# Rider heads of the stash laid three rows apart, so that one transfer of twelve rows takes the place of three of four rows

**Profile.** The page is one execution under the profiler, slowest core; times in us unless marked ns, Lnnn a source line. Parts: engine busy times, 40 slices in busy tenths (PEclk is TensorE's granted clock), DMA queues, the critical chain, the costliest instruction groups (busy, mean ns, idle before and its releaser), DMA issues.

```text
span 514.0 us, 6158 instructions; the slowest of 8 cores (505.0 to 514.0 us)
## 1 busy us (share of the span) xinstructions
PE 474.7 (92%) x1882; PEld 263.9 (51%) x1882; DVE 442.3 (86%) x502; ACT 293.4 (57%) x445; POOL 371.0 (72%) x314
## 2 busy tenths in 40 slices
PE   5999888899999999999799985999999999999993
PEld 3856663455454555555455542555556555334452
DVE  4379999999989999999999992999999998955691
ACT  5889977728777746735453406123217533446784
POOL 5267986699789966997688965756568944234886
PEclk9999999999999999999899996999999999855997
DMA  8613265404645141021500351008400000000122
GB/s 185 139 45 108 74 174 152 104 0 78 79 79 124 43 121 28 1 44 24 112 22 1 89 118 35 13 12 123 80 16 27 15 27 25 3 13 0 53 82 68
DMA packets 23528, 32.60 MB, mean 63 GB/s; under 512 B 3336, under 2 KB 22080, under 8 KB 23424
## 3 DMA queue, kind: packets, MB, share of 16 engines
q1 hardware_dynamic: 23496, 32.21, 27.6%
HBM read 11.82 MB, written 9.49 MB: 41 GB/s over the span
## 4 chain that ended last, share of the span: by engine, by line
PE 58%; DVE 10%; issue 10%; POOL 7%; ACT 7%; DMA 4%; SPq 3%; POOLq 0%; DVEq 0%; ACTq 0%
PE acc L1206 24%; PE bc L1188 11%; POOL home L878 4%; PE side L1164 4%; DVE prod L1092 4%; PE acc L1204 3%; PE side L1246 3%; PE bc L1233 3%; DMA stack<-part 2%; DMA tok_in<-in_x 2%; PE side L1137 2%; PE side L1172 2%; ACT home L919 2%; PE side L1243 2%; PE bc L1164 1%
## 5 line engine op out<-in xcount | busy, mean ns | idle before, releaser
L1206 PE MATMUL acc<-prod,wo 128*128 128x392 f32 x522 | 195.1, 496 | 1.0 <-POOL prod L871 1.0
L1092 DVE TENSOR_TENSOR prod<-bc,VAL 128x784 f32<-128x784 f32 x192 | 180.8, 962 | 11.4 <-PE bc L1188 7.9
L871 POOL TENSOR_TENSOR prod<-prod 128x392 f32<-128x392 f32 x123 | 129.0, 1061 | 64.3 <-DVE prod L1092 64.0
L1206 PEld LDWEIGHTS acc<-prod,wo 128*128 128x128 f32 x522 | 96.6, 190 | 59.6 <-issue 11.7
L1188 PE MATMUL bc<-stack,sel 128*128 128x392 f16 x432 | 100.8, 340 | 5.8 <-DVE prod L1092 4.5
L1102 DVE SCALAR_TENSOR_TENSOR strip<-XP,taps,strip 96x448 f32<-96x448 f32 x105 | 71.3, 679 | 18.0 <-ACT strip L993 16.9
L1188 PEld LDWEIGHTS bc<-stack,sel 128*128 128x128 f16 x432 | 40.6, 99 | 71.7 <-issue 31.1
L603 POOL TENSOR_TENSOR part<-att,part 108x1260 f16<-108x1260 f32 (+3 forms) x24 | 60.7, 2547 | 10.7 <-ACT part L625 8.0
L625 ACT ACTIVATE part<-att 108x1260 f16<-108x1260 f32 (+1 forms) x18 | 43.1, 2412 | 27.2 <-DMA stack<-part 15.7
L878 POOL TENSOR_TENSOR home<-home,signed 96x448 f32<-96x448 f32 x40 | 45.3, 1134 | 16.4 <-ACT signed L1008 8.8
L616 ACT ACTIVATE att<-side,ba 108x392 f32<-108x392 f32 (+1 forms) x42 | 39.8, 987 | 29.0 <-PE side L1164 25.5
(11 more groups left out here) (120 smaller groups left out, 612.0 us busy)
## 6 DMA issues: line engine op xcount, KB each, us to landing
tok_in<-in_x SPq DMA_DIRECT2D x35, 168.0 KB, 3.8
stack<-part SPq DMA_DIRECT2D x18, 275.3 KB
out<-tok_out SPq DMA_DIRECT2D x28, 168.0 KB, 2.1
stack<-part SPq DMA_DIRECT2D x18, 256.9 KB
part_stash<-part SPq DMA_DIRECT2D x6, 275.3 KB
stack<-part_stash SPq DMA_DIRECT2D x18, 91.8 KB
part_stash<-part SPq DMA_DIRECT2D x6, 256.9 KB
stack<-part_stash SPq DMA_DIRECT2D x18, 85.6 KB
```

What stands on the lines that cost most here:

```text
L871: nc.gpsimd.tensor_tensor(p[:, 0, :], p[:, 0, :], p[:, 1, :], ALU.add).then_inc(done("gpsimd", ("pre",)), 1)
L1092: nc.vector.tensor_tensor(prod[:, slot_no(i, g) % PRODUCTS, :, :].rearrange("c a (i j) -> c a i j", j=WIN), b, v, ALU.mult).then_inc(done( ...
L1206: last = nc.tensor.matmul(acc[0:LANES, 0:UNIT], wo[:, :], prod[:, slot_no(i, g) % PRODUCTS, a, :], start=False, stop=s == LAST[c] and a == ...
```

**Starting point.**

| | before |
|---|---|
| median of three runs | 514.72 us |
| the profiled execution's own time | 515.78 us |
| its span on the slowest core (core 7); all cores | 514.0 us; 505.0 to 514.0 us |
| TensorE matmuls busy | 474.7 us (92%) |
| VectorE / GpSimd / ScalarE busy | 442.3 / 371.0 / 293.4 us |
| granted TensorE clock, mean, by core | 0.954 (core 7) to 0.977 (core 6) |
| rider transfers, plain | 36, of 91.8 KB (half 0) and 85.6 KB (half 1) |
| rider transfers, shifted | 12, of 30.5 and 28.5 KB |
| the image's own stack transfers | 36 of 275.3 or 256.9 KB, 36 of 30.5 or 28.5 KB |

**Computes.**

```python
v = x @ W_v                                   # values, cut into 3x3 patches: v_un
x_pool = x.reshape(b, h, 2, w, 2, c).mean(axis=(2, 4))
a = (x_pool @ W_a + b_a).reshape(b, h*w, HEADS, KK, KK).transpose(0, 2, 1, 3, 4)
a = jax.nn.softmax(a * scale, axis=-1)        # 9 x 9 weights for each head and pixel
out = jnp.einsum('bnpqk,bnpkd->bnpqd', a, v_un)
# the 3x3 outputs of all pixels are added back where they overlap (fold), then
y = folded @ W_o + b_o
# x = x + attention(_gn(x));  x = x + depthwise(_gn(x), sign(w))
```

**Change tried.** The order of the heads in the softmax rows is permuted on the host (weights `W_a`, bias `b_a`, and the 0/1 matrix `select`): the heads of rider group g lie at places g, g+3, g+6, g+9 of the twelve, not at 4g to 4g+3. A stash part has 36 rows (three variants of twelve heads), so the rows of group g are now every third row of it, for all three variants. One transfer with a row step of three brings the twelve rows that three transfers of four adjacent rows brought; the shifted fourth transfer stays one of four rows. The same bytes go into the same rows of the stack.

```diff
-                    DONE["xstack", i, h, p] = riders_stacked[h][p], VARIANTS * DMAS * i
+                    DONE["xstack", i, h, p] = riders_stacked[h][p], 2 * DMAS * i
...
-                n = ROWS[h] * GRID
-                for v in range(VARIANTS):
-                    row = MAIN + (p * VARIANTS + v) * RIDERS
-                    was = v % TAPS * HEADS + RIDERS * (i - 1)
-                    to = stack[h][row:row + RIDERS].rearrange("r q (a b) i j -> r (q a) b (i j)", b=TAPS)
-                    of = part_stash[h, p][was:was + RIDERS].rearrange("r q (a b) i j -> r (q a) b (i j)", b=TAPS)
-                    if v < TAPS:
-                        to, of = (t[:, :, :, 0:n].rearrange("r a b n -> r (a b) n") for t in (to, of))
-                    else:
-
-                        to, of = to[:, :, 2, 0:n - 1], of[:, :, 0, 1:n]
-                    sp.dma_start(to, of).then_inc(riders_stacked[h][p], DMAS)
+                row, many, n = MAIN + p * VARIANTS * RIDERS, TAPS * RIDERS, ROWS[h] * GRID
+                kept = part_stash[h, p].rearrange("r q k i j -> r (q k) (i j)")[i - 1:PN:TAPS]
+                to = stack[h][row:row + many].rearrange("r q k i j -> r (q k) (i j)")
+                sp.dma_start(to[:, :, 0:n], kept[:, :, 0:n]).then_inc(riders_stacked[h][p], DMAS)
+
+                row += many
+                kept, to = (t.rearrange("r (a b) n -> r a b n", b=TAPS) for t in (
+                    kept[0:RIDERS], stack[h][row:row + RIDERS].rearrange("r q k i j -> r (q k) (i j)")))
+                sp.dma_start(to[:, :, 2, 0:n - 1], kept[:, :, 0, 1:n]).then_inc(riders_stacked[h][p], DMAS)
...
+    place = np.arange(HEADS)
+    heads = RIDERS * (place % TAPS) + place // TAPS
...
-        np.asarray(inputs["L0_conv_W_a"]).reshape(CH, HEADS, KK, KK).transpose(0, 3, 2, 1))
+        np.asarray(inputs["L0_conv_W_a"]).reshape(CH, HEADS, KK, KK)[:, heads].transpose(0, 3, 2, 1))
```

More of the change, by code:

```diff
@@ L1299 @@
     variant = np.concatenate([variant, ridden // RIDERS % VARIANTS])
-    head = np.concatenate([row % HEADS, HEADS + ridden % RIDERS]) == np.arange(LANES)[:, None] // DIM
+    place = np.arange(HEADS)
+    heads = RIDERS * (place % TAPS) + place // TAPS
+    head = np.concatenate([heads[row % HEADS], HEADS + ridden % RIDERS]) == np.arange(LANES)[:, None] // DIM
     fed = [variant == q for q in range(TAPS)] + [variant >= TAPS - 1]
@@ L1312 @@
     arrays["in_L0_conv_W_a"] = np.ascontiguousarray(
-        np.asarray(inputs["L0_conv_W_a"]).reshape(CH, HEADS, KK, KK).transpose(0, 3, 2, 1))
+        np.asarray(inputs["L0_conv_W_a"]).reshape(CH, HEADS, KK, KK)[:, heads].transpose(0, 3, 2, 1))
     arrays["in_L0_conv_b_a"] = np.ascontiguousarray(
-        np.asarray(inputs["L0_conv_b_a"]).reshape(HEADS, KK, KK).transpose(1, 0, 2).reshape(QN, KK))
+        np.asarray(inputs["L0_conv_b_a"]).reshape(HEADS, KK, KK)[heads].transpose(1, 0, 2).reshape(QN, KK))
     arrays["ident"], arrays["group"], arrays["select"] = ident, group, select
```

**Effect.** The kernel now needs 0.86% less time.

| | before | after |
|---|---|---|
| median of 15 runs each | 514.31 us | 510.62 us |
| ratio, 95% interval | | 0.9914 (0.9887 to 0.9941) |
| slowest core's span in the profiled execution | 514.0 us | 506.6 us |
| that execution's own time | 515.78 us | 508.36 us |
| mean of the eight spans | 508.7 us | 504.2 us |

What follows compares the result with a forecast made beforehand. TensorE's queue, 92% busy, was taken as the bound over most of the span; 5.2 us (earlier landing) plus 1.5 us (clock), with a little for cores whose stall goes wholly, made about 7.5 us: 507 us, within 502 to 513.5.

Steps and rivals of the forecast that it cites:

- That one wait for a transfer: Around 300 us ScalarE waits 15.7 us for the stack transfer behind eight rider transfers; the only place the change can pay.
- the rival that the busy engines were an imbalance of the own transfers: Twelve rows spread no better than four; only some 2 us of issue time saved, near 513.5 us; within 1%: chance 0.24.
- That the four-row transfers crowd a few engines: From 306 to 312 us, 3.4 of 16 engines were busy; read as four-row transfers sitting on about four engines.
- the riders take a third of their time: Six rider transfers, 551 KB, ahead of the stack transfer: 7.8 us over four engines, 2.6 us over twelve.
- the riders' backlog, 5.2 us: Rider transfers queued ahead of the stack transfer; their backlog was to end about 5.2 us sooner, near 307 us.
- the rate of one engine, 71 GB/s / 4: DMA rate at 306 to 312 us, taken as four engines working off riders; twelve were to need a third of the time.
- the 1.5 us and more that were counted: TensorE's clock, 0.50 from 312 to 318 us, falls less after a shorter stand: 1.5 us and some after it.
- cores whose stall goes wholly: A little more gain, without a separate figure, from cores on which the stall would vanish.
- the stand to be shortened is 7.9 us: TensorE's wait for ScalarE's late emptying of the accumulator, expected to shrink from 7.9 us to about 2.7.
- other places add nothing: Other stages wait for no transfer of the riders, so nothing was added there.

**Why the prediction was right in its mechanism and too large in its sum.**

Forecast were 507 us, 7.5 us less than before, and most of the chance (0.72) was put on a gain of over 1%; the kernel took 510.62 us in place of 514.31 (ratio 0.9914, 0.9887 to 0.9941), 4.4 us less by the ratio and just within 1%. The main cause: at one place, around 300 us, ScalarE waits for a stack transfer of the image's own rows, queued behind the rider transfers (those that bring the four heads of image 0) of image 3, half 0, and this holds up the emptying of TensorE's accumulator. With the riders spread over twelve rows that own transfer lands 3.2 us sooner: from the first rider transfer to ScalarE's copy, which waits for it, 20.6 us passed before and 17.4 after (means of the cores). TensorE's stand behind the copy falls from 6.1 to 2.85 us. With the change made at this place alone, the kernel had the same stand, 2.9 us, and a ratio of 0.9894 (0.9838 to 0.9949).

- That one wait for a transfer is what the change acts on: right. With the image's own transfers issued ahead of the riders in the kernel before, the stand was zero on all cores and the time 506.1 us, ratio 0.9815. This also answers the rival that the busy engines were an imbalance of the own transfers and not the riders'. (That rival's 513.5 us doesn't fit its own 2 us of issue time, which give 512.7.)
- That the four-row transfers crowd a few engines, and that it isn't the number of transfers to issue: right. In the packet records at most four rider rows were in flight before, and twelve after. With six rider transfers that each cover all twelve rows and a third of the columns, SyncE came to the own transfer 1.7 us later than with the change, and ScalarE's copy and TensorE's stand were the same to 0.1 us. The share of the DMA engines at work from 290 to 298 us rose from 0.40 to 0.46 before to 0.65 to 0.73 after, and to 0.75 on core 1 from 290 to 296. The Trainium skill, "DMA: Bandwidth & Descriptors", section "Why a DMA increments its semaphore by 16 and not by 1", says that a transfer runs on the largest number of engines up to 16 that divides the slowest dimension of both sides: four for four rows, twelve for twelve. By that rule, the trace agrees: four and twelve rows in flight, and 0.75 x 16 is 12.
- That over twelve engines the riders take a third of their time, and that the own transfer lands sooner by as much as the riders' backlog, 5.2 us: this is the step that failed. It landed 3.2 us sooner. The sum kept the rate of one engine, 71 GB/s / 4, while three times as many work. In the packet records a rider row of 23,490 bytes took 1.86 us before and 2.66 us with the change, 12.6 and 8.8 GB/s for an engine. Six rows one after the other on each of four engines became two on each of twelve: by these times 11.2 us became 5.3, an estimate, and the last rider row did end 6.7 us sooner (16.1 and 9.4 us after the first rider transfer). But the rows of the own transfer behind them took 0.65 us each in place of 0.46, and the last of them ended 7.3 us after the last rider row, where it had been 3.8 us. Why the own rows slow down too isn't shown. The rate itself was not the riders' either: in the stretch it was read from, 306 to 312 us on core 7, no rider row started, and 34 rows of the own transfer did.
- What makes a row slower is where it lands. With the rider rows laid two partitions apart in the stack, and still twelve at once, a rider row took 1.56 us and an own row 0.55; the own transfer landed 6.0 us sooner than before (20.6 - 14.6), and the stand was 0.2 us. The mean over all 23,496 packets of the execution was 94.8 ns of engine time before, 105.6 ns with the change and 93 ns with the rows apart (the share of SyncE's queue in the time of the sixteen engines, mean of the eight cores, 27.36% x 16 x 508.7 us, 30.76% x 16 x 504.2 us and 27.40% x 16 x 499.4 us, divided by the packets). Reading twelve adjacent rows in place of every third row of the stash left a rider row at 2.66 us and the copy and the stand where they were, so it isn't the source.
- That a shorter stand gives TensorE's clock back: right, but smaller than the 1.5 us and more that were counted. In the 6 us after TensorE's restart the granted clock was 0.57 of full speed before and 0.69 after, means of the cores: 0.7 us of full clock (6 x 0.12), an estimate. The mean of the eight spans fell by 3.0 us (508.1 us over 16 executions, 505.1 over 15), no more than the 3.2 us of the stand; the single profiled executions lie 4.6 us apart (508.7 and 504.2). So the runs show the clock's rise, but not what it brings in time. The slowest core gained more than the mean, 4.4 us by the ratio. The stands had differed between cores, up to 9.2 us, and now lie between 2.3 and 3.5, which may be why; it was not tried.
- That a little more comes from cores whose stall goes wholly: wrong. No core's stand went wholly; 2.3 us was the shortest.
- That the stand to be shortened is 7.9 us: this was the slowest core's. The eight cores stood 3.9 to 9.2 us, 6.1 in the mean. It did little harm, as the sum used how much sooner the transfer lands. But the slowest core is not the same in each execution, and a stand read from the one that was slowest is too long for most of the others.
- That other places add nothing: not contradicted. With the change at one place alone the ratio was 0.9894 against 0.9914, which leaves room for a few tenths of a per cent.

That 510.6 us lies within the stated 502 to 513.5 owes something to the width of the range: two of its three gains, the landing and the clock, came out smaller than counted, and the third didn't come.

The Trainium skill, "SBUF — State Buffer", section "Door 1: The DMA port swizzle", says that four neighbouring partitions share one DMA port, so that rows 96 to 107 reach three ports and every second row from 96 to 118 six. By that rule, the trace agrees in direction: 2.66 us for a rider row with the first, 1.56 with the second. It agrees only in part, though: by the rule the four-row transfers put four rows on one port as well, yet a rider row took 1.86 us in the kernel before. What at the destination is the limit therefore stays open; the two kernels differ only in the partitions of the rider rows, so the destination is shown and the ports are not.

**What to carry to other kernels.**

When a copy waits for a transfer, look at what was queued ahead of it and at how many of the sixteen engines work just before it lands: here 0.21 of them, at 71 GB/s, in the last 6 us. Ask first whether the urgent transfer can go ahead of the others; that one swap in the list gave a ratio of 0.9815 here, where the spread over more rows gave 0.9914. When rows are spread over more engines, don't scale the rate of one engine up, and take that rate from the packets in question and not from a stretch in which others run. Look where the rows land, and take a stall's length from all cores, not from the slowest. A gain of a few us is better read from the mean span of all cores over many executions than from one profiled pair: 3.0 us against 4.6 here.

**What the runs showed of the hardware that was not expected.**

- Twelve rows of 23,490 bytes written at once to twelve neighbouring partitions took 2.66 us each, and 1.56 us each to every second partition; four at once to four neighbouring ones took 1.86 us. Packets of the transfer behind them slowed as well, from 0.46 to 0.65 us.
- Issuing the rider transfers took 3.0 us (two of twelve rows) or 4.6 us (six with a third of the columns), the two shifted ones included, and ScalarE's copy started after the same 17.4 us. Behind this queue, time saved in issuing was only waiting moved.
- With the four-row transfers the copy's start differed between cores by 5 us (18.6 to 23.6 us after the first rider transfer), and with twelve rows by 1.1 us (16.9 to 18.0). The time of a rider row differed in the same way, 1.43 us on the core with the earliest copy and 2.42 on that with the latest before, 2.61 to 2.71 on all cores after. Why some cores were slower was not tried.
